# Filtered cross attention by batch behind its search, and a narrow context norm step by step beside x's norm

**Profiler page.** One profiled execution on the slowest core, in us unless ns is written; L12 is line 12 of the kernel. 1 busy time (PEld: TensorE's weight loads), 2 busy tenths in 40 slices (PEclk: granted clock), 3 DMA queues, 4 the chain that ended last, 5 costly groups with the idle time before them and its releaser, 6 DMA issues.

```text
span 1394.8 us, 18923 instructions
## 1 busy us (share of the span) xinstructions
PE 1298.4 (93%) x6944; PEld 722.1 (52%) x6944; DVE 712.9 (51%) x1945; ACT 520.0 (37%) x1217; POOL 256.3 (18%) x336
## 2 busy tenths in 40 slices
PE   7999999968999999999999888999999887889999
PEld 4664444447745444556456544444655475545443
DVE  4744333334556433677577454533677387435433
ACT  2355122224335222156066225333355454024233
POOL 0115000150102100000000102599533242000000
PEclk9999999969979999999999889999799868979999
DMA  7000100100000100100000000010300001000110
GB/s 278 1 1 1 64 27 23 47 3 2 2 0 1 33 32 16 46 1 2 1 1 2 0 1 1 31 31 15 121 1 1 1 2 53 0 0 1 40 36 16
DMA packets 8267, 32.66 MB, mean 23 GB/s; under 512 B 1296, under 2 KB 2416, under 8 KB 7536
## 3 DMA queue, kind: packets, MB, share of 16 engines
q1 hardware_dynamic: 8176, 31.46, 6.3%
HBM read 30.67 MB, written 0.52 MB: 22 GB/s over the span
## 4 chain that ended last, share of the span: by engine, by line
PE 87%; DVE 7%; ACT 2%; POOL 1%; issue 1%; DMA 0%; POOLq 0%; SPq 0%; DVEq 0%; ACTq 0%
PE bank L212 81%; PE bank L548 3%; DVE arena L1157 1%; PE bank L1710 1%; PE bank L575 1%; PE bank L731 0%; DMA early_params<-in_params_l0a 0%; PE bank L1020 0%; DVE arena L3135 0%; DVE arena L1855 0%; PE bank L2046 0%; DVE arena L324 0%; ACT hidden L2164 0%; PE bank L1742 0%; DVE arena L374 0%
## 5 line engine op out<-in xcount | busy, mean ns | idle before, releaser
L2623 DVE TENSOR_TENSOR arena<-arena,bank 128x512 f32<-128x512 f32 (+1 forms) x240 | 160.6, 686 | 286.5 <-PE bank L212 168.0
L212 PE MATMUL bank<-arena 32*128 32x96 f32 (+12 forms) x2036 | 259.7, 412 | 32.3 <-ACT arena L3100 10.1
L212 PE MATMUL bank<-h,expert_weights 128*128 128x512 f32 (+1 forms) x536 | 261.9, 593 | 0.0
L212 PE MATMUL bank<-arena,expert_weights 128*128 128x512 f32 (+1 forms) x480 | 237.8, 593 | 0.0
L212 PEld LDWEIGHTS bank<-arena 32*128 32x128 f32 (+7 forms) x2036 | 154.9, 192 | 99.3 <-issue 29.5
L212 PEld LDWEIGHTS bank<-h,expert_weights 128*128 128x128 f32 (+1 forms) x536 | 99.9, 188 | 123.8 <-issue 119.4
L212 PEld LDWEIGHTS bank<-arena,expert_weights 128*128 128x128 f32 (+1 forms) x480 | 91.0, 190 | 109.3 <-issue 95.2
L2512 ACT ACTIVATE arena<-bank 128x512 f32<-128x512 f32 (+1 forms) x112 | 66.9, 597 | 198.1 <-PE bank L212 198.1
L212 PE MATMUL bank<-scaled_h,expert_weights 128*128 128x512 f32 x168 | 85.8, 592 | 0.0
L2512 ACT ACTIVATE arena<-bank,params_l3f 128x512 f32<-128x512 f32 x64 | 43.4, 687 | 69.0 <-PE bank L212 68.9
L2512 ACT ACTIVATE arena<-bank,params_l2f 128x512 f32<-128x512 f32 x64 | 43.5, 687 | 66.1 <-PE bank L212 66.0
(11 more groups left out here) (345 smaller groups left out, 1848.3 us busy)
## 6 DMA issues: line engine op xcount, KB each, us to landing
expert_weights<-in_l0f_experts SPq DMA_DIRECT2D x8, 768.0 KB, 4.5
expert_weights<-in_l1f_experts SPq DMA_DIRECT2D x8, 544.0 KB, 4.0
expert_weights<-in_l2f_experts SPq DMA_DIRECT2D x8, 512.0 KB, 3.5
early_params<-in_dft SPq DMA_DIRECT2D x2, 2048.0 KB, 10.1
expert_weights<-in_l3f_experts SPq DMA_DIRECT2D x8, 512.0 KB, 3.5
early_params<-in_params_l2a SPq DMA_DIRECT2D x1, 2061.5 KB, 11.4
params_l3x<-in_params_l3x SPq DMA_DIRECT2D x1, 1288.5 KB, 14.1
early_params<-in_params_l0x SPq DMA_DIRECT2D x1, 1024.5 KB, 7.9
```

The lines of the kernel that those rows point to most:

```text
L212: return self.nc.tensor.matmul(out, lhsT, rhs, start=start, stop=stop, skip_group_check=True)
L2623: v.tensor_tensor(self.slot(k), self.slot(k), other, ALU.mult).then_inc(self.hidden_ready, 1)
```

**Starting point.**

- median of 3 runs: 1392.85 us (1392.52 to 1395.68)
- the profiled execution's own time: 1396.64 us
- its span in the trace: 1394.8 us
- TensorE busy (matmuls): 1298.4 us, 93%
- VectorE busy: 712.9 us, 51%
- ScalarE busy: 520.0 us, 37%
- GpSimd busy: 256.3 us, 18%
- mean granted TensorE clock: 0.936
- TensorE's share of the chain that ended last: 87%
- VectorE's share of that chain: 7%

**Computes.**

```python
xn = layer_norm(x, norm_g, norm_b)
xfn = layer_norm(xf, tnorm_g, tnorm_b)
q = xn @ Wq + bq
k = xfn @ Wk + bk
v = xfn @ Wv + bv
```

```python
topv, topi = jax.lax.top_k(scores, K_TOP)
probs = jax.nn.softmax(topv, axis=-1)
attn_mean = attn.mean(axis=1)
c_t = (attn_mean @ V) * text_mask
x = layernorm(x_text, g_norm_in, b_norm_in)
scale_in, shift_in = split(c_t @ W_film_in + b_film_in)
x = x * (1.0 + mod_gate * scale_in) + mod_gate * shift_in
y = s4d(x, ...)        # irfft(rfft(x) * rfft(K)) + x * D_skip
scale_out, shift_out = split(c_t @ W_film_out + b_film_out)
y = y * (1.0 + mod_gate * scale_out) + mod_gate * shift_out
xt = x_text + y        # then a norm, a two-layer network and a norm
```

**Patch.** A new class does the context norm with one instruction for both batches where that is possible, in banks 4 and 5, and its steps are called between the steps of `x`'s norm; the context's projections now come behind both norms. In layer 3 the second norm of the tokens on GpSimd moves behind the first masks, the first batch's context and modulation are done inside the search, the taps' transform moves to the search's last tile, and the spectra are made, multiplied and transformed back for each batch by itself, on 128 columns in place of 256. ScalarE takes the copies and the film results that VectorE took. ScalarE copies the next tile's scores ahead of the taps.

```diff
+class ContextNorm:
+    def __init__(self, c, s, out, scratch):
+        self.c, self.s, self.out = c, s, out
+        self.centered, self.squares = scratch
+        self.rstd = c.peaks[0:L, 0:B]
+        kept = dict(centered="q_projected", squares="probs_ready", taken="q_taken", means="shifted_scores_ready",
+                    roots="out_taken", scales="v_ready", spread="weighted", out="recips_expanded")
+        self.step = {name: c.since("narrow_" + other) for name, other in kept.items()}
+        for other in kept.values():
+            c.counted("narrow_" + other, 1)
...
+    def center(self, pe):
+        c = self.c
+        c.mm(c.bank[4][0:CD, 0:B * L], c.const("center96", CD), c.ctx_t[0:CD, :]).then_inc(self.step["centered"].semaphore, 1)
+    def square(self, act):
+        c = self.c
+        act.wait_ge(*self.step["centered"].at(1))
+        c.nc.scalar.activation(self.squares[0:CD, :], c.bank[4][0:CD, 0:B * L],
+                               ACT.Square).then_inc(self.step["squares"].semaphore, 1)
+    def take(self, dve):
+        c = self.c
+        dve.wait_ge(*self.step["squares"].at(1))
+        c.nc.vector.tensor_copy(self.centered[0:CD, :], c.bank[4][0:CD, 0:B * L]).then_inc(self.step["taken"].semaphore, 1)
+    def means(self, pe):
+        c = self.c
+        pe.wait_ge(*self.step["squares"].at(1))
+        for b in range(B):
+            last = c.mm(c.bank[5][0:L, b:b + 1], self.squares[0:CD, b * L:(b + 1) * L], c.const("mean96", CD)[:, 0:1])
+        last.then_inc(self.step["means"].semaphore, 1)
+    def root(self, act):
+        c = self.c
+        act.wait_ge(*self.step["means"].at(1))
+        c.nc.scalar.activation(self.rstd, c.bank[5][0:L, 0:B], ACT.Sqrt, bias=c.const("eps", L),
+                               scale=1.0).then_inc(self.step["roots"].semaphore, 1)
+    def invert(self, dve):
+        dve.wait_ge(*self.step["roots"].at(1))
+        self.c.nc.vector.reciprocal(self.rstd, self.rstd).then_inc(self.step["scales"].semaphore, 1)
+    def spread(self, pe):
+        c = self.c
+        pe.wait_ge(*self.step["scales"].at(1))
+        pe.wait_ge(*self.step["taken"].at(1))
+        for b in range(B):
+            last = c.mm(c.bank[4][0:CD, b * L:(b + 1) * L], self.rstd[:, b:b + 1].broadcast_to([L, CD]),
+                        c.const("ident")[0:L, 0:L])
+        last.then_inc(self.step["spread"].semaphore, 1)
+    def scale(self, dve):
+        c, v = self.c, self.c.nc.vector
+        dve.wait_ge(*self.step["spread"].at(1))
+        c.dve_then(dve, v.tensor_tensor(self.out[0:CD, :], self.centered[0:CD, :], c.bank[4][0:CD, 0:B * L], ALU.mult))
+        v.tensor_scalar(self.out[0:CD, :], self.out[0:CD, :], c.par(self.s, "tg", CD), c.par(self.s, "tb", CD), ALU.mult,
+                        ALU.add).then_inc(self.step["out"].semaphore, 1)
...
-            self.ln.tensor(pe, self.ctx_norm)
-        self.ln.tensor(pe, self.norm, self.project_context)
+            self.ln.tensor(pe, self.norm, self.ctx_norm.center, self.ctx_norm.means, self.ctx_norm.spread)
+            self.project_context(pe)
+        else:
+            self.ln.tensor(pe, self.norm, self.project_context)
...
-            self.ln.vector(dve, self.ctx_norm)
-        self.ln.vector(dve, self.norm, self.take_context)
+            self.ln.vector(dve, self.norm, self.ctx_norm.take, self.ctx_norm.invert)
+            self.ctx_norm.scale(dve)
+            self.take_context(dve)
+        else:
+            self.ln.vector(dve, self.norm, self.take_context)
...
+    CT, FILM_IN, TURNED, SPECTRUM, FILTERED, FILM_OUT = (7, 0), ((6, 7), (1, 3)), (2, 0), ((6, 7), (4, 5)), (2, 1), ((6, 7), (4, 5))
...
+    def transform(self, pe, banks, column, done):
+        c = self.c
+        for m in range(8):
+            for t in range(TT):
+                last = c.mm(c.bank[banks[m // 4]][:, m % 4 * D:(m % 4 + 1) * D],
+                            c.dft[:, 0, t * N + m * P:t * N + (m + 1) * P],
+                            self.tokens_major[:, t, column * D:(column + 1) * D], start=(t == 0), stop=(t == TT - 1))
+        last.then_inc(done, 1)
+    def filter_tokens(self, pe, b):
+        c = self.c
+        pe.wait_ge(self.product_ready, b + 1)
+        for m in range(8):
+            last = c.mm(c.bank[self.FILTERED[b]][:, :], self.product[:, b, m, :], c.dft[:, 1, m * S:(m + 1) * S],
+                        start=(m == 0), stop=(m == 7))
+        last.then_inc(self.y_ready, 1)
+    def film_out(self, pe, b):
+        pe.wait_ge(self.product_ready, b + 1)
+        self.film(pe, "film_out", b, self.FILM_OUT[b], self.out_film_ready)
...
+            if t == 6:
+                self.film_in(pe, 0)
+            if t == 7:
+                pe.wait_ge(self.taps.moved_ready, 4)
+                pe.wait_ge(self.taps.taps_placed, 64)
+                pe.wait_ge(self.dft_loaded, 32)
+                self.transform(pe, (4, 5), 2, self.taps_transformed)
             if t >= 2:
                 self.turn_average(pe, t - 2)
...
-        pe.wait_ge(self.ct_taken, 2)
+            if t == 5:
+                self.weigh_context(pe, 0)
+        self.turn_tokens(pe, 0)
+        pe.wait_ge(self.tokens_major_ready, 1)
+        self.transform(pe, self.SPECTRUM[0], 0, self.spectrum_ready)
+        self.turn_average(pe, NT - 2)
+        self.turn_average(pe, NT - 1)
+        self.weigh_context(pe, 1)
+        self.film_in(pe, 1)
+        self.turn_tokens(pe, 1)
+        pe.wait_ge(self.tokens_major_ready, 2)
         pe.wait_ge(self.taps_spectrum_ready, 2)
-        self.film(pe, "film_in", 0)
...
-        self.film(pe, "film_out", 1)
+        self.transform(pe, self.SPECTRUM[1], 1, self.spectrum_ready)
+        self.film_out(pe, 0)
+        self.filter_tokens(pe, 0)
+        self.film_out(pe, 1)
+        self.filter_tokens(pe, 1)
         self.ln.tensor(pe, self.norm_ffn)
...
+    def take_film(self, act, n, b):
+        c = self.c
+        banks, ready = (self.FILM_IN, self.film_ready) if n == 0 else (self.FILM_OUT, self.out_film_ready)
+        taken = self.film_taken if n == 0 else self.out_film_taken
+        gate, cut = c.par("l3x", "gate"), slice(b * S, (b + 1) * S)
+        if b == 0:
+            act.wait_ge(self.film_const_ready, n + 1)
+        if n == 1:
+            act.wait_ge(self.mod_ready_of[b], 1)
+        for part, taking in enumerate((self.mod[:, cut], c.bent[:, b, :])):
+            act.wait_ge(ready, 2 * b + part + 1)
+            c.nc.scalar.activation(taking, c.bank[banks[b][part]][:, :], ACT.Identity, scale=gate,
+                                   bias=self.film_const[:, 2 * n + part:2 * n + part + 1]).then_inc(taken, 1)
+    def take_attn(self, act, b):
+        act.wait_ge(self.attn_turned, TT * (b + 1))
+        self.c.nc.scalar.copy(self.attn_t[0:L, b * S:(b + 1) * S],
+                              self.c.bank[2 + b][0:L, :]).then_inc(self.attn_t_ready, 1)
+    def take_ct(self, act, b):
+        act.wait_ge(self.ct_ready, b + 1)
+        self.c.nc.scalar.copy(self.ct[:, b * S:(b + 1) * S], self.c.bank[self.CT[b]][:, :]).then_inc(self.ct_taken, 1)
+    def take_tokens(self, act, b):
+        act.wait_ge(self.x_turned, b + 1)
+        self.c.nc.scalar.copy(self.tokens_major[:, :, b * D:(b + 1) * D],
+                              self.c.bank[self.TURNED[b]][:, :].rearrange("p (t d) -> p t d", t=TT)).then_inc(
+                                  self.tokens_major_ready, 1)
+    def copy_scores(self, act, t):
+        act.wait_ge(self.scores_ready, t + 1)
+        if t >= 2:
+            act.wait_ge(self.masked, t - 1)
+        self.c.nc.scalar.copy(self.work[:, t % 2, :], self.c.bank[t % 2][:, 0:4 * L]).then_inc(self.work_ready, 1)
     def scalar(self, act):
         c = self.c
         self.ln.scalar(act, self.norm)
         for i in range(2):
             c.nc.scalar.activation(self.rstd_in[:, i, :], c.bank[2 + i][:, 0:4], ACT.Sqrt, bias=c.const("eps_squared"),
                                    scale=1.0 + EPS).then_inc(self.std_in_ready, 1)
+        self.copy_scores(act, 0)
         for t in range(NT):
-            act.wait_ge(self.scores_ready, t + 1)
-            if t >= 2:
-                act.wait_ge(self.masked, t - 1)
-            c.nc.scalar.copy(self.work[:, t % 2, :], c.bank[t % 2][:, 0:4 * L]).then_inc(self.work_ready, 1)
             act.wait_ge(self.peak_ready, t + 1)
             top = c.totals[:, 32 * (t % 2):32 * (t % 2) + 32].rearrange("p (h k) -> p h k", h=4)[:, :, 0]
             c.nc.scalar.activation(c.peaks[:, 4 * (t % 2):4 * (t % 2) + 4], top, ACT.Identity,
...
                 last = c.nc.scalar.activation(c.probs[:, t % 2, cut], c.bank[t % 2][:, cut], ACT.Exp,
                                               bias=c.peaks[:, 4 * (t % 2) + h:4 * (t % 2) + h + 1], scale=1.0)
             last.then_inc(self.exp_ready, 1)
+            if t == 5:
+                self.take_ct(act, 0)
+            if t:
+                self.scale_by_sums(act, t - 1)
+            if t + 1 < NT:
+                self.copy_scores(act, t + 1)
```

(147 more changed lines are left out.)

58 lines of the change are left out of this document (16 added, 42 removed).

**Estimate beforehand.** The prediction took the chain of waits through TensorE, VectorE and ScalarE in turn as the bound. It took 9 us from layer 3's cross attention and 1 from layer 2: 1393 less 10, 1383 us, between 1376 and 1389.

**Outcome.** Change in run time: -1.5%.

| | this kernel | before, same chip | ratio, 95% interval |
|---|---|---|---|
| median of 4 runs each | 1372.22 us (1370.78 to 1381.07) | 1392.68 us (1390.40 to 1395.68) | 0.9854 (0.9817 to 0.9892) |

The account below looks back on a forecast made before the run.

Parts of the forecast that it names:

- The tail: Layer 3's cross attention, taps' transform to second centering of the following norm: 57.6 us in place of 64.9, 7.3 less.
- the step that failed: Layer 3's search: an earlier third search leaves about 3 us at TensorE's taps; added films and weighing cost perhaps 1.
- The search: Layer 3: moving GpSimd's kept-token masks and second norm away starts the third search some 4 us sooner, about 3 left.
- Layer 2: Context norm no longer keeps x's norm back, 5.3 us; its projections ahead of q give 4 back; net 1 us.
- a few us more: A clock that stays high over shorter idle stretches, as in x's centering, could add this gain; not in the sum.
- The other side: Layer 3's search: ScalarE and TensorE delay each of the last four tiles by 2 us, giving 1398 us; slower: 0.03.

Follow-up runs that it names:

- layer 3's part of the change alone: The whole change without the class ContextNorm and its calls, so layer 2 is as in the kernel before: 1378.52 us, ratio 0.9894 to before.
- layer 2's part alone: The kernel before with only its context norm replaced by ContextNorm, layer 3 as before: 1388.61 us, ratio 0.9941 to before.

**Why the forecast fell short.**

The forecast was 1383 us, 10 us less than before, in a range of 1376 to 1389. The kernel took 1372.2 us, 20 us less. The direction was right; the size was half of what was measured.

The main cause of the measured gain is that the first batch's chain (weighing the values, film, modulation, turn) and the taps' transform run inside VectorE's search, where TensorE and ScalarE had idle time. It is measured in layer 3's cross attention, on the stretch from TensorE's first scores to the second centering of the norm behind the filter. With that batch's steps put back behind the search, and all else as changed, this stretch takes 111.5 us and not 98.5, against 114.0 before; so 13.0 of the stretch's 15.5 us hang on it, 10.9 of them as a later start of the first token transform. With layer 3's part of the change alone the kernel took 1378.5 us, a ratio of 0.9894 to before. The losses when one piece is put back (13.0 us here, 3.9 and 3.4 below) add up to more than 15.5, so they are not shares of it. No run took back the narrower transforms or ScalarE's copies alone.

**The tail.** The forecast counted 57.6 us from the taps' transform to that second centering, 7.3 less than before. The trace has 58.5 (1144.93 to 1203.41), 6.4 less. The sum held, but in part by luck, as two of its terms missed in opposite directions. The three transforms, counted at 8.8 us each, took 7.4, 7.4 and 8.9, which is 2.8 less: the 8.8 was read where the granted clock was 0.82, and the two short ones ran at 1.00. The second batch's turns, weighing, film and hand-overs, counted at 10.6, took 14.4. The way back with its films took 17.2 where 17.6 was counted, and the last modulation 3.2 where 2.9 was.

**Where the tail starts: the step that failed.** The forecast let the taps' transform begin only about 2 us sooner, 3 from a shorter search less 1 for the work added in it. It began 9.1 us sooner, 40.0 us after the first scores in place of 49.1. Of these, 3.3 come from the search, and 5.8, one tile's search, from its place: it now stands ahead of the turn of tile 5's averages, and so no longer waits for that tile's sums. The forecast counted nothing for the place. With only that order put back, the transform started 6.0 us later, TensorE stood idle 4.02 us ahead of the turn, and the stretch grew by 3.9 us. So the stretch gave 15.5 us and not 9. Without the new place it would have given 11.6; the 2.6 us still above the forecast are 1.1 of an earlier start and 1.2 of a shorter tail, and the forecast's own rounding of 9.3 to 9.

**The search.** That the kept-token masks and the second norm on GpSimd hold up the third search, worth about 3 us, was right: the third tile's scores were copied 12.6 us after the first scores in place of 16.7, 4.0 sooner as forecast, and the sixth tile's 3.3 sooner; up to there the chain of waits is TensorE's in one piece of 32.15 us. With the old order put back, the copy of the sixth tile's scores came 35.8 us after TensorE's first scores in place of 32.2, and the stretch grew by 3.4 us. The 1 us that the added films and weighing were to cost did not come: from the sixth to the eighth copy of scores 11.8 us pass before and after.

**Layer 2.** The forecast took 5.3 us for the context norm that no longer stands ahead, and 4 back for its projections behind x's norm, net 1. The 5.3 went. From the end of x's norm to q's first scores 4.5 us pass in place of 2.0, so 2.5 came back and not 4. And x's norm itself took 8.7 us in place of 13.3, at a granted clock of 0.80 in place of 0.51. TensorE's idle time ahead of it was 0.84 us, where before the context norm's small matmuls and a 3.2 us wait came first. That the idle time is the reason is argued; that the norm keeps a higher clock was seen in all five profiled executions with the new norm, at 0.80 to 1.00, with layer 2's part alone too. The forecast named this ("a few us more") and left it out of the sum. Together 7.4 us up to the first scores; 3.6 of them are lost again in the scores behind, at a lower clock. The stage took 66.6 us in all five kernels profiled with the new norm, against 70.4 and 72.9 in two without it. With this part alone the kernel had a ratio of 0.9941 to before (0.9913 to 0.9970).

The 2.89 us of one scaling beside a GpSimd memset was read rightly as removable. In the trace before it ended within 0.05 us of the 3.51 us memset (788.38 and 788.33); after, the memset ends at 781.99 and the scaling, at 785.85, takes 0.36 us. The Trainium skill, "GPSIMD Engine Reference", section "Key points", says that GpSimd shares its SBUF interfaces with VectorE, in contention with VectorE's instructions in a 2-port mode or with two SBUF inputs; the trace agrees in part: the slow instruction reads and writes SBUF, while the multiply just ahead of it, which also reads PSUM, took 0.23 us beside GpSimd. The second batch's multiply, recorded from 785.73, took 2.65 us and ended with the scaling at 788.38, so it may have waited behind it. But three reciprocals of at most 128x4, which also read and write SBUF, took 0.16 to 0.18 us beside the memset in the trace after. No run here moved the memset alone, so this is argued from the two traces.

**The other side.** The way to 1398 us, ScalarE and TensorE holding each of the last tiles back by 2 us, did not happen: the last three copies of scores came 5.9 us apart, before and after, and the one ahead of them 7.2 us behind its forerunner where it was 7.0 before.

**What cancels.** Between the two profiled executions the start was 5.1 us shorter (1.1 of it a transfer that landed sooner) and the last experts' stage 6.2 us longer, with the same instructions. The parts that repeat are 15.3 to 15.5 us in layer 3's stretch, 1.4 to 4.0 behind it, where the instructions are unchanged, and 3.8 to 6.3 in layer 2, together 20.5 to 25.8. The timed runs show 20.3, with an interval of 15.0 to 25.5. Why the experts' stage met the lower clock in two of seven profiled executions is open.

**What to carry to other kernels.**

When work moves ahead of a wait in an engine's own order, find which wait it now stands ahead of: here the same transform ahead of one in-order turn began a whole tile sooner. Where one engine's serial search sets the pace, put the first batch's whole chain beside it and leave only the second's behind. Judge such a change by the distance between two events of the changed stage, and check stages with the same instructions for clock differences before adding up spans.

**What the runs showed of the hardware.**

- A stage of identical instructions differed by 6.4 us between executions (the last experts' stage, 126.1 to 126.3 us in five and 132.5 in two), and in a long one a fully busy TensorE was granted 0.50 over 6.00 us and 0.54 over the next 6.00.
- The same 64 matmuls (128x128, f32) took 7.41 us at a granted clock of 1.00 and 8.82 to 8.85 us at 0.82.
- A scaling of 96x77 on VectorE took 2.89 us beside a GpSimd memset, and 0.36 us for twice the columns without one; reciprocals of up to 128x4 beside the memset took 0.16 to 0.18 us.
